# Unrolled loops, an earlier input load, a two-queue entry, and a last attention batch that prepares the graph convolution

### What is the reference?

```python
h = jnp.maximum(_layernorm(x), 0.0)
q, k, v = (split_heads(h @ W + b) for W, b in ((Wq, bq), (Wk, bk), (Wv, bv)))
scores = einsum('bhqd,bhkd->bhqk', q, k) / sqrt(HD) + beta * adj
scores = where(adj > 0, scores, -9e15)
x = x + einsum('bhqk,bhkd->bhqd', softmax(scores), v)          # x1
h = jnp.maximum(_layernorm(x), 0.0)
for wl, b_l, ws, b_s, wr, b_r, g, beta in layers:               # 2 layers
    u = einsum('bid,bjd->bij', h, h) / sqrt(D)
    delta = softmax(u) * adj
    attn = delta / (delta.sum(-1) + 1e-10)
    ctx = (attn * upper) @ (h @ wl.T + b_l) + diag(attn) * (h @ ws.T + b_s) \
        + (attn * lower) @ (h @ wr.T + b_r)
    h = relu(layernorm(ctx) * g + beta)
x = x + h
```

### Which lines change?

The two hardware loops become straight code. In attention the next x is loaded once the group-2 stack copies of the running batch are issued, not after the next batch's group 0. At the entry TensorE runs 36 and then 12 small matmuls on the identity, the weights are split ahead of h, the mask of batch 0 is built by row block, and the first 16 stack copies are issued by SP and ACT, half each. The last attention batch loads the first-layer weights and x1 of batch 0, and does the weight transposes and splits, the normalisation and the transposition of h in its own steps; two similarity blocks end the attention block. The last x1 is scaled through three banks; its residual is added and its rows are stored in the second block. Second-layer weights are taken in the order right, self, left.

```diff
@@ walk, attention and convolution @@
-            with nc.Fori(0, (NB - 2) // 2, engines=[eng.engine], hint_back_edge=True) as i:
+            for i in range(0, (NB - 2) // 2):
-            with nc.Fori(1, NB // 2 - 1, engines=[eng.engine], hint_back_edge=True) as i:
+            for i in range(1, NB // 2 - 1):
@@ attention, constants @@
+        WARM_UP = [36, 12]
+        V_BANK, OUT_BANK, LAST_OUT_BANK = [2, 0, 1, 2], [2, 2, 2, 2], [2, 0, 1, 2]
+        NEXT_STATS_STEPS, NEXT_AGGR_STEPS = [4, 4, 11, 14], [4, 13, 15, 15]
+        CHUNK_STEPS = [16, 17, 18, 22, 24, 25, 26, 28, 31]
+        NEXT_Z_STEPS, NEXT_HT_STEPS = [21, 32, 32, 33], [34, 38, 42]
+        def stack_first_heads(eng, half):
+            eng.wait_ge(qk_hi, 2)
+            eng.wait_ge(qk_lo, 2)
+            for j in range(HG):
+                for s in (2 * half, 2 * half + 1):
+                    q, k = STACKED[s]
+                    eng.dma_start(stack[cols(s, HD), j, :, :].bitcast(F32),
+                        qk_src[cols(j, HD), 0, q:k + 1:k - q, :].bitcast(F32)).then_inc(stack_in[0][j], 16)
@@ attention, sync @@
             def body(b, par, prev, cur, nxt):
                 c = b + 1
-                if nxt:
-                    sp.wait_ge(z_ready, b * R + R)
-                    sp.dma_start(x_norm[:, :, :], x_v[c]).then_inc(x_in, 16)
+                if cur and not nxt:
+                    sp.wait_ge(shifted, b * UN)
+                    for r in range(R):
+                        sp.dma_start(next_x[:, r, 0:D], x1_v[0][:, r]).then_inc(hand_over.x1_loaded, 16)
+                    for w, tile in zip(next_matrices, next_raw):
+                        sp.dma_start(tile, w.rearrange("(c p) n -> p c n", p=P)).then_inc(hand_over.weights_in, 16)
...
                     stack_group(b, par, 2)
+                if nxt and c < NB - 1:
+                    sp.wait_ge(z_ready, c * R + R)
+                    sp.dma_start(x_norm[:, :, :], x_v[c + 1]).then_inc(x_in, 16)
...
-            stack_group(0, 0, 0)
+            sp.wait_ge(z_ready, R)
+            sp.dma_start(x_norm[:, :, :], x_v[1]).then_inc(x_in, 16)
+            stack_first_heads(sp, 0)
             walk(sp, body)
-            sp.wait_ge(x1_free, NB * R * 16 + R * 16)
@@ attention, tensor @@
+            def transpose_chunk(k):
+                m, ch = CHUNKS[k]
...
+                for o in range(C):
+                    last = nc.tensor.transpose(ps_mm[k % 3][:, cols(o)], next_raw[m][:, o, cols(ch)], ident[:, :])
+                last.then_inc(wt_mm, 1)
...
+            for n in range(WARM_UP[0]):
+                nc.tensor.matmul(ps_scores[n % 2][:, 0:P], ident[:, :], ident[:, :], start=True, stop=True)
...
             walk(pe, body)
+            pe.wait_ge(h_hi_ready, NB * C + C)
+            pe.wait_ge(h_lo_ready, NB * C + C)
+            pe.wait_ge(shifted, NB * UN)
+            similarity_block(nc, hand_over, 0, (h_hi, h_lo), C, U_FIRST_BLOCK[0] * P, N).then_inc(hand_over.u_mm, 1)
+            similarity_block(nc, hand_over, 1, (h_hi, h_lo), C, U_FIRST_BLOCK[1] * P, N)
@@ attention, vector @@
+            def chunk_hi(k):
+                nc.vector.tensor_copy(w_hi[:, m, ch, :], ps_mm[k % 3][:, 0:D]).then_inc(wt_hi, 1)
+            def chunk_lo(k):
+                nc.vector.tensor_tensor(w_lo[:, m, ch, :], ps_mm[k % 3][:, 0:D], w_hi[:, m, ch, :].bitcast(F32),
+                                        ALU.subtract).then_inc(wt_lo, 1)
@@ convolution, sync @@
+            for m, v in enumerate((bl, br, bs)):
+                sp.dma_start(bias[:, 0, m, :], v[0].partition_broadcast(P)).then_inc(bias_in, 16)
             load_adj(0, 0)
+            for r in range(R):
+                sp.wait_ge(hand_over.x1_added, hand_over.x1_all_added - R + r + 1)
+                sp.dma_start(x1_v[NB - 1][:, r], mixed[:, r]).then_inc(hand_over.x1_free, 16)
+            for m, w in ((1, wr), (2, ws), (0, wl)):
+                if m == 0:
+                    sp.wait_ge(hand_over.x1_free, hand_over.x1_stored)
+                sp.dma_start(raw[m], w[L - 1].rearrange("(c p) n -> p c n", p=P)).then_inc(weights_in[m], 16)
@@ convolution, gpsimd @@
+            for r in range(R):
+                pool.tensor_tensor(mixed[:, r], mixed[:, r], hand_over.x_res_or_z[:, r], ALU.add
+                                   ).then_inc(hand_over.x1_added, 1)
@@ convolution, tensor @@
-            for n in range(SECOND):
-                transpose_chunk(n)
-            for c in range(C):
-                features(0, c, first=True)
-            pe.wait_ge(wt_lo, SECOND)
+            pe.sem_inc(ht_mm, C)
             walk(pe, pair)
```

### What did one profiled run look like?

One profiled execution on the slowest core, in us unless ns is written; L12 is line 12 of the kernel. 1 busy time (PEld: TensorE's weight loads), 2 busy tenths in 40 slices (PEclk: granted clock), 3 DMA queues, 4 the chain that ended last, 5 costly groups with the idle time before them and its releaser, 6 DMA issues.

```text
span 2407.7 us, 59938 instructions
## 1 busy us (share of the span) xinstructions
PE 2333.8 (97%) x19446; PEld 2147.0 (89%) x19446; DVE 1827.5 (76%) x4551; ACT 1412.3 (59%) x3190; POOL 926.0 (38%) x957
## 2 busy tenths in 40 slices
PE   6999999999999999997999999999999999999998
PEld 5888888888888888875999999999999999999998
DVE  4777877777777877765769778687787786877867
ACT  3889888888989888886333332333323333333232
POOL 2223332233223332221354545445454545454544
PEclk9999999999999999998999999999999999999999
DMA  5466556555566556544202011010020100201100
GB/s 150 116 159 162 138 141 163 144 121 134 144 159 159 142 140 163 141 117 128 72 19 65 7 56 33 19 45 27 18 71 1 62 27 19 62 10 53 37 1 27
DMA packets 123645, 207.90 MB, mean 86 GB/s; under 512 B 18417, under 2 KB 63985, under 8 KB 123377
## 3 DMA queue, kind: packets, MB, share of 16 engines
q1 hardware_dynamic: 123376, 204.28, 32.4%
HBM read 78.39 MB, written 25.17 MB: 43 GB/s over the span
## 4 chain that ended last, share of the span: by engine, by line
PE 44%; DVE 4%; issue 3%; POOL 1%; ACT 0%; DVEq 0%; POOLq 0%; ACTq 0%
PE b_ps_rows L980 22%; PE b_ps_mixed L1013 11%; PE b_ps_u L967 8%; PE b_ps_t L997 2%; PE b_ps_t L953 1%; DVE b_z L1148 1%; PE b_ps_u L972 1%; DVE b_h_lo L1154 1%; DVE b_bn_m L1226 1%; DVE b_mixed L1219 1%; POOL b_at_diag L883 1%; POOL b_rows L897 0%; POOL b_rstd_x L861 0%; DVE b_mv_m L1231 0%; DVE b_at L1206 0%
## 5 line engine op out<-in xcount | busy, mean ns | idle before, releaser
L503 ACT ACTIVATE a_probs<-a_probs,a_neg_max 128x512 f32<-128x512 f32 x768 | 554.0, 723 | 80.1 <-DVE a_neg_max L617 76.3
L380 PE MATMUL a_ps_probs_t<-a_ident,a_probs 128*128 128x128 f32 x3072 | 462.1, 273 | 6.1 <-ACT a_probs_t L496 4.8
L380 PEld LDWEIGHTS a_ps_probs_t<-a_ident,a_probs 128*128 128x128 f32 x3072 | 374.6, 141 | 85.0 <-ACT a_probs L503 7.1
L897 POOL TENSOR_TENSOR b_rows<-b_full,b_rows 128x384 fp32r<-128x384 f32 x256 | 278.9, 1089 | 350.3 <-ACT b_rows L1084 350.3
L980 PE MATMUL b_ps_rows<-b_w_hi,b_h_lo 128*128 128x384 f32 x1152 | 401.4, 348 | 0.0
L980 PE MATMUL b_ps_rows<-b_w_hi,b_h_hi 128*128 128x384 f32 x1152 | 387.6, 336 | 0.0
L980 PE MATMUL b_ps_rows<-b_w_lo,b_h_hi 128*128 128x384 f32 x1152 | 387.4, 336 | 0.0
L496 ACT ACTIVATE a_probs_t<-a_ps_probs_t 128x512 f32<-128x512 f32 x592 | 350.5, 592 | 58.4 <-PE a_ps_probs_t L380 58.4
L369 PE MATMUL a_ps_scores<-a_stack 128*128 128x512 f32 x768 | 340.1, 443 | 22.2 <-DVE a_neg_max L617 19.2
L617 DVE CUSTOM_DVE_ANT_0 a_probs<-a_ps_scores,a_neg_adj_odd 128x512 f32<-128x512 f32 x384 | 260.2, 686 | 89.7 <-PE a_ps_scores L369 85.8
L1084 ACT ACTIVATE b_rows<-b_full 128x384 fp32r<-128x384 f32 x256 | 134.2, 524 | 323.0 <-DVE b_full L1201 321.3
(11 more groups left out here) (139 smaller groups left out, 4807.0 us busy)
## 6 DMA issues: line engine op xcount, KB each, us to landing
a_stack<-a_qk_src SPq DMA_DIRECT2D x768, 128.0 KB, 2.6
adj_or_delta<-in_adj_dram SPq DMA_DIRECT2D x16, 1024.0 KB, 9.4
x_or_own<-in_x_dram SPq DMA_DIRECT2D x16, 768.0 KB, 4.7
a_x_res<-in_x_dram SPq DMA_DIRECT2D x16, 768.0 KB, 4.7
x_dram<-a_x SPq DMA_DIRECT2D x64, 192.0 KB, 2.0
out_dram<-z_or_y SPq DMA_DIRECT2D x64, 192.0 KB, 2.3
b_adj_even<-in_adj_dram SPq DMA_DIRECT2D x8, 1024.0 KB, 5.2
b_adj_odd<-in_adj_dram SPq DMA_DIRECT2D x8, 1024.0 KB, 7.2
```

The lines of the kernel that those rows point to most:

```text
L380: last = nc.tensor.transpose(ps_probs_t[u % 2][:, cols(k)], probs[:, u % 4, cols(k)], ident[:, :])
L503: act.activation(probs[:, n % 4, :], probs[:, n % 4, :], ACT.Exp, scale=-1.0, bias=neg_max[:, n:n + 1], accum_out=row_sum[:, par, r, h:h + ...
L897: pool.tensor_tensor(rows[:, m, 1, r, :], full[:, k % 4, :], rows[:, m, 0, r, :].bitcast(F32), ALU.subtract).then_inc(rows_lo, 1)
```

### How fast was the old version?

| | |
|---|---|
| time, median of 3 | 2406.38 us (2406.25 to 2409.89) |
| profiled execution, its own time | 2409.52 us |
| its span | 2407.7 us |
| PE busy | 2333.8 us (97%) |
| PEld busy | 2147.0 us (89%) |
| DVE busy | 1827.5 us (76%) |
| ACT busy | 1412.3 us (59%) |
| POOL busy | 926.0 us (38%) |
| 60 to 1125 us (attention): PE, DVE, ACT busy of 1065.0 | 1043.56, 818.03, 946.29 |
| 1154 to 2370 us (convolution): PE, DVE, ACT busy of 1216.0 | 1207.43, 939.59, 425.96 |
| granted TensorE clock, mean | 0.994 |

### What was predicted before the run?

The prediction took the kernel as bound by TensorE away from its edges, with none of that work removed. Savings of 13 + 9 + 6 + 9 = 37 us gave 2369 us, between 2357 and 2384 us.

### What happened to the run time?

Run time went down by 1.6%.

| | before | after |
|---|---|---|
| time, median | 2406.32 us (2403.31 to 2409.89) | 2368.06 us (2367.68 to 2368.35) |
| ratio to before, 95% interval | | 0.984 (0.9826 to 0.9855) |
| span of the profiled execution | 2407.7 us | 2366.0 us |
| PE busy | 2333.8 us (97%) | 2336.1 us (99%) |
| granted TensorE clock, mean | 0.994 | 0.996 |

The kernel is 38.3 us faster by the medians and 41.7 us by the spans of the two profiled executions. The traces are compared by landmarks that both have: the start of the first exponential of an attention batch, the first copy of split rows in a convolution step, and the end. The differences of the last column are taken between neighbouring rows. The profiled execution of the kernel before took 2409.52 us against a median of 2406.32, so the stages add up to some 3 us more than the medians do.

A forecast was written before the change was run, and what follows sets the result against it.

The forecast's parts named there:

- Entry: Start of the kernel: sooner x, copies on two queues, mask by rows and raised clock start the first unit at about 28 us, saving 13 us.
- Attention: Attention batches: TensorE's row-minimum waits, 11.1 us in 13 places, and the loop edges should mostly go, saving 9 us.
- discount: Attention batches: the waits of 11.1 us and the loop edges were expected only mostly to go, so 9 us was counted.
- Convolution: Convolution loop: five issue gaps at the back edges, 5.4 us, and smaller ones on entering and leaving go, saving 6 us.
- Handover: From attention to convolution: about 16 us of a 20.1 us stretch goes, 3 and 4 us are given back, net 9 us.
- The first: Handover: of 20.1 us from the last output transposes to the first similarity product, about 16 us goes.
- The second: Handover: the last batch takes on some 16 us of VectorE work, mostly in its idle time, costing 3 us.
- The third: Handover: the adjacency of batch 0, requested only in the second block, lands after it is wanted, costing 4 us.
- The way to end slower: Batches and convolution steps: straight code runs short of instructions, 1.1 us each, 53 us, giving 2422 us; chance of slower 0.04.

### Why was the prediction right in its total, and where its steps missed?

The forecast was 2369 us and the kernel takes 2368.06 us, a ratio of 0.984 (0.9826 to 0.9855). It summed four stretches in which TensorE stands still. The largest cause of the gain is the earlier request of the next x: with only that put back, the changed kernel takes 2383.24 us, 15.2 of the 38.3 us between the medians of before and after. By its trace, which is of the slowest of its four executions and 18.9 us longer, 8.7 us of that lie ahead of batch 1 and 10.3 us in the fourteen batches behind it. The next parts are the handover between the blocks, 11.6 us by the traces of before and after, which no run took back by itself, and the straight code: the changed kernel with its loops back is slower by 10.8 us, and the kernel before in straight code faster by 11.0 us. These figures come from different runs and needn't add up to the microsecond. The stages of the traces add up to 41.7 us against 37 forecast; that the medians, 38.3 us apart, came within 1 us of the forecast is in part luck, since three of the four stages were forecast too small or too large by 1 to 3 us.

**Entry: 13 us forecast, 11.7 measured.** The step said that with x sooner, copies on two queues, a mask by rows and a raised clock the first unit would start at 28 us; its row minimum started at 27.11, 14.1 us sooner than before, and 11.7 us of that were left where batch 1 begins. Right in size and wrong in one of its causes. The second queue brought nothing: with all sixteen copies issued by SP again the kernel takes 2367.36 us and batch 1 begins at 94.97 us, against 95.92 with two queues, because a copy on two queues takes 4.4 us to land and on one 2.4. Nearly three quarters of the entry's gain is the request of x, 8.7 us. Without the matmuls that raise the clock ahead of the projections, the projections' matmuls start 0.43 us apart until 19.4 us instead of 0.23, the first row minimum comes 2.1 us later, and batch 1 begins 1.7 us later, which is no more than runs with the same entry differ by. The mask by rows and the weights split ahead of h weren't tried one by one.

**Attention: 9 us forecast, 12.0 measured.** The mechanism was right and the term was too small. It took TensorE's waits put down to the row minimum, 11.1 us, and a discount. The discount was the miss: from the start of batch 1 to the start of batch 15 TensorE stood still for 11.1 us before, 10.8 of them in these waits, and for 1.0 us after. The other 2.0 us are shorter busy time for the same work, which the step had at nothing. The windows show it, first before, then after (stretch, length, PE busy, PEld busy, DVE, ACT and POOL busy, each with its instructions, granted clock, DMA share, GB/s):

```profile
107.62:1054.66 947.04, 935.98 (x10331) 802.46 (x10332) 738.58 (x1918) 846.14 (x2030) 266.53 (x126) 1.00 0.58 144
```

```profile
95.92:1030.92 935.00, 934.01 (x10334) 799.44 (x10333) 737.54 (x1918) 840.09 (x2031) 266.08 (x126) 1.00 0.59 147
```

The step didn't say how much was due to x and how much to the loop edges. Straight code alone, in the kernel before, took the fourteen batches from 947.0 to 945.5 us; x late in the changed kernel took them from 935.0 to 945.3. So x is the larger part by far. With x early the loop costs 3.9 us, of which 2.5 us are lost where it is left and not at its back edges.

**Convolution: 6 us forecast, 6.3 measured.** The step said that five issue gaps at the loop's back edges, 5.4 us, would go. Four of the five stand at back edges, 1.1 to 1.5 us each, and the fifth, 0.15 us, where the loop is left; at the remaining edge 0.8 us of waiting is put down to VectorE. The issue gaps went to 0.3 us, and straight code alone in the kernel before won 6.1 us of this stretch, so nothing else is needed to explain it. The price of a loop isn't one number, though: the changed kernel with its loops back loses 7.5 us in this stretch, of which only 1.5 us in the steps across the back edges and 5.3 us where the loop is left, with one issue gap of 2.1 us.

**Handover: 9 us net forecast, 11.6 measured, from three steps that each missed a little.** The first said that 16 us would go between the last output transposes and the convolution. From the first of these transposes to the first projection it was 26.4 us (1127.74 to 1154.17) and is 9.2 us (1102.46 to 1111.66): 17.2 won. The second said that the work taken on by the last batch would cost 3 us. It cost nothing that can be seen: from the beginning of batch 15 to its output transposes it was 73.1 us and is 71.5. The added work on VectorE filled idle time: in this stretch it goes from 43.76 us busy to 56.84, 13.1 us more. The third said that the adjacency of batch 0 would come late and cost 4 us. It did, at 6.0 us: with its load put ahead of the bias loads TensorE's wait there fell to 2.19 us. With the slower matmuls behind the wait, at a granted clock of 0.50, it is 9.6 us from the first projection to the first split where it was 2.4: 7.2 us given back. Together 17.2 and 1.5 us won and 7.2 given back make the 11.6.

**The way to end slower** was straight code that runs short of instructions, a gap of 1.1 us in each batch and step, 53 us. No such gaps appeared: batches 4 to 14 in straight code take 66.74 to 66.81 us each, and the longest issue gap of TensorE before a similarity product is 0.2 us.

### What carries over to other kernels?

A load whose consumer stands first in an in-order engine's next stage belongs as far ahead as its buffer is free; here moving one 0.6 us issue past a row of waits and copies was worth more than any other part that was taken back alone, 15.2 us. When several small waits repeat in every pass, compare them with all of the bound engine's idle time in that stretch: here they were 10.8 of 11.1 us, 10.1 us of it went, and a discount only made the forecast worse. Before adding a second issuing queue, look at the DMA engines' busy share and the time from issue to landing: with a share of 0.92 on one queue, the second only made each copy land later. And price a loop in the kernel that it is to stand in: the convolution's loop cost some 0.8 to 1.5 us at an edge in one kernel, and 0.2 to 0.6 us at an edge and 5.3 us at its end in the other.

### What did the runs show of the hardware?

- Sixteen copies of 128 KB issued by one engine start 0.65 us apart and land 2.4 us after issue (median); by two engines they start about 0.48 us apart (21.2 to 28.4 us) and land after 4.4 us. Issuing them also holds ScalarE for 7.8 us.
- Loop edges differ in price with what surrounds them: 0.2 to 0.7 us every second batch in attention with x early, and 1.1 us for the one in the convolution of the kernel before whose timeline row is shown here. In the changed kernel with its loops back no edge of the convolution shows such a gap, and leaving the loop shows one of 2.1 us:

```profile
1463.37 0.49 PE L967 MATMUL b_ps_u<-b_h_hi,b_h_lo 128*128 128x512 f32 x1 [1.08 <-issue]
```

- A late transfer costs more than its wait. After TensorE's stand of 6.0 us its matmuls of 384 columns took 0.53 us, at a granted clock of 0.50, for about 3 us before they were back at 0.33. With a stand of 2.19 us the first took 0.44 and the next 0.34, but from 1122.67 they took 0.5 us as well, the granted clock being 0.50 from 1122.75 to 1126: the slow stretch came later and wasn't spared. Behind the issue gap of 2.1 us where the loop is left, the clock is 0.50 for 3.3 us too.
